# Self-attention's queries and keys projected with tokens along the rows, and spread to pairs of heads by transfers from SBUF to SBUF

### What does this kernel compute?

```python
# x: (4, 256, 256), all float32
x = x + cross_attention(layernorm(x), ctx, ctx, W, bias, mask)   # 4096 keys per batch
y = layernorm(x)
q, k, v = (einsum('bnc,hc->bnh', y, W).reshape(b, n, 16, 16) for W in (Wq, Wk, Wv))
weight = softmax(einsum('bimd,bjmd->bmij', q * 16**-.25, k * 16**-.25))
a = einsum('bmij,bjmd->bimd', weight, v).reshape(b, n, 256)
x = x + einsum('bnh,ch->bnc', a, Wout) + bout
x = x + routed_ffn(layernorm(x), ...)                            # 64 experts, 64 wide
```

### Which lines change?

The projection now takes the weights as the stationary operand, so its output has the 128 features of 8 heads on the partitions and the 256 tokens along the row: `qkT[p, u, part, token]`, u being the half of the heads, part being keys hi, keys lo, queries hi, queries lo. The queries and keys of a head then go to its 64 rows of `kq` by four transfers from SBUF to SBUF of 16 partitions x 2 x 1 KB. That is 32 transfers for each half, 64 for each batch, all issued by SyncE: for batch 0 after the transfers of block 2 of cross-attention's last turn, for batches 1 to 3 in self-attention, where SyncE has three other transfers. The transposes `turn_qk` and `turn_pair` and the copies after them go, `kq` has a second buffer for self-attention, and rounds of scores in `STEPS` come earlier.

```diff
         self.XN = sb("XN", [P, NQ, D])
         self.x_hi = sb("x_hi", [P, DC, SQ], F32R)
         self.x_lo = sb("x_lo", [P, DC, SQ], F32R)
-        self.q4 = [sb("q4", [P, NQ, HEADS, 4, DH], F32R)]
-        self.k4 = [sb("k4", [P, NQ, HEADS, 4, DH], F32R)]
-        kq = sb("kq", [P, self.PAIRS, 2, SQ], F32R)
-        self.kq, self.kT, self.qT = kq, kq[:, :, 0, :], kq[:, :, 1, :]
+        self.qkT = sb("qkT", [P, 2, 4, SQ], F32R)
+        self.kq = [sb("kq", [P, self.PAIRS, 2, SQ], F32R)]
         self.negmax = sb("negmax", [P, NQ, HEADS])
         self.mz = sb("mz", [P, 2, NQ, P], F32R)
         self.mT = sb("mT", [P, 2, SQ], F32R)
...
         self.qkhi_done = sem("qkhi_done")
         self.qklo_done = sem("qklo_done")
         self.vraw_done = sem("vraw_done")
-        self.turned = sem("turned")
-        self.kT_done = sem("kT_done")
-        self.qT_done = sem("qT_done")
-        self.kq_done = sem("kq_done")
+        self.spread = [sem(f"spread{u}") for u in range(2)]
         self.sel_done = sem("sel_done")
         self.smax_done = sem("smax_done")
         self.max_done = sem("max_done")
...
         self.psS2, self.psS = psS2, [psS2[:, n * BANK:(n + 1) * BANK] for n in range(2)]
         self.psX, self.psV, self.psM = psX, psV, psM
-    def fours(self, b):
-        n = 1 if b == 2 else 0
-        return self.q4[n], self.k4[n]
+    def pairs_of(self, b):
+        kq = self.kq[b % 2]
+        return kq[:, :, 0, :], kq[:, :, 1, :]
+    def spread_heads(self, sp, b, u):
+        sp.wait_ge(self.qklo_done, 2 * b + u + 1)
+        DH = self.DH
+        for m in range(8):
+            h = 8 * u + m
+            for a, parts in enumerate((slice(0, 3, 2), slice(1, 4, 2), slice(0, 4, 3), slice(1, 3, 1))):
+                row = self.ROWS * (h % 2) + DH * a
+                sp.dma_start(self.kq[b % 2][row:row + DH, h // 2, :, :].bitcast(F32),
+                             self.qkT[DH * m:DH * (m + 1), u, parts, :].bitcast(F32)).then_inc(self.spread[u], 16)
+    def wait_spread(self, eng, b, u):
+        wait(eng, self.spread[u], 16 * 8 * 4 * (b + 1))
...
         self.nc.vector.tensor_tensor(self.x_lo[:], ps[:].rearrange("p (c q) -> p c q", c=self.DC),
                                      self.x_hi[:].bitcast(F32), ALU.subtract).then_inc(self.xlo_done, 1)
-    def qk_lo_parts(self, dve, b, t, ps):
-        D, DH, HEADS = self.D, self.DH, self.HEADS
-        q4, k4 = self.fours(b)
-        dve.wait_ge(self.qkhi_done, 2 * (self.NQ * b + t) + 2)
-        for half, (x4, hi, slots) in enumerate(((q4, 0, slice(2, 4)), (k4, 0, slice(1, 4, 2)))):
-            src = ps[:, half * D:(half + 1) * D].rearrange("p (h a d) -> p h a d", a=1, d=DH)
-            self.nc.vector.tensor_tensor(x4[:, t, :, slots, :], src.to_broadcast([P, HEADS, 2, DH]),
-                                         x4[:, t, :, hi:hi + 1, :].bitcast(F32).to_broadcast([P, HEADS, 2, DH]),
-                                         ALU.subtract).then_inc(self.qklo_done, 1)
-    def copy_keys(self, dve, b, u):
-        dve.wait_ge(self.turned, self.PAIRS * b + 2 * u + 1)
-        self.nc.vector.tensor_copy(self.kT[:, 2 * u:2 * u + 2, :], self.psS[0].rearrange("p (g k) -> p g k", g=2)
-                                   ).then_inc(self.kT_done, 1)
+    def qk_lo_parts(self, dve, b, u, ps):
+        dve.wait_ge(self.qkhi_done, 2 * b + u + 1)
+        self.nc.vector.tensor_tensor(self.qkT[:, u, 1:4:2, :], ps.rearrange("p (a q) -> p a q", a=2),
+                                     self.qkT[:, u, 0:3:2, :].bitcast(F32), ALU.subtract).then_inc(self.qklo_done, 1)
     def maximum(self, dve, b, h):
...
         act.wait_ge(self.qk_done, self.NQ + 1)
         self.nc.scalar.activation(self.qk_raw[:], ps, ACT.Copy).then_inc(self.qkraw_done, 1)
-    def qk_hi_parts(self, act, b, t, ps):
-        D, DH, HEADS = self.D, self.DH, self.HEADS
-        q4, k4 = self.fours(b)
-        act.wait_ge(self.qk_done, self.NQ * b + t + 1)
-        if b == 1 and t == 0:
+    def qk_hi_parts(self, act, b, u, ps):
+        act.wait_ge(self.qk_done, 2 * b + u + 1)
+        if b == 1 and u == 0:
             act.wait_ge(self.qkraw_done, 1)
-        for half, (x4, slots) in enumerate(((q4, slice(0, 2)), (k4, slice(0, 4, 2)))):
-            src = ps[:, half * D:(half + 1) * D].rearrange("p (h a d) -> p h a d", a=1, d=DH)
-            self.nc.scalar.activation(x4[:, t, :, slots, :], src.to_broadcast([P, HEADS, 2, DH]),
-                                      ACT.Copy).then_inc(self.qkhi_done, 1)
-    def copy_queries(self, act, b, u):
-        act.wait_ge(self.turned, self.PAIRS * b + 2 * u + 2)
-        self.nc.scalar.activation(self.qT[:, 2 * u:2 * u + 2, :], self.psS[1].rearrange("p (g q) -> p g q", g=2),
-                                  ACT.Copy).then_inc(self.qT_done, 1)
-    def copy_pair(self, act, b, g, ps):
-        act.wait_ge(self.turned, self.PAIRS * b + g + 1)
-        self.nc.scalar.activation(self.kq[:, g], ps.rearrange("p (a q) -> p a q", a=2), ACT.Copy).then_inc(self.kq_done, 1)
+        self.wait_spread(act, b - 1, u)
+        self.nc.scalar.activation(self.qkT[:, u, 0:3:2, :], ps.rearrange("p (a q) -> p a q", a=2), ACT.Copy
+                                  ).then_inc(self.qkhi_done, 1)
     def save_values(self, act, b):
         act.wait_ge(self.v_done, b + 1)
...
                 n += 1
         return last
-    def project_qk(self, pe, b, t, ps):
-        pe.wait_ge(self.xlo_done, b + 1)
+    def project_qk(self, pe, b, u, ps):
+        pe.wait_ge(self.xhi_done, b + 1)
         if b == 0:
             pe.wait_ge(self.wlo_done, 1)
-        self.project(t, ps, slice(0, 2 * self.D)).then_inc(self.qk_done, 1)
-    def turn_qk(self, pe, u):
-        if u == 0:
-            pe.wait_ge(self.identr_done, 1)
-        pe.wait_ge(self.qklo_done, 2 * self.NQ)
-        wait(pe, self.max_done, 4 * u)
-        q4, k4 = self.fours(0)
-        for ps, x4 in zip(self.psS, (k4, q4)):
-            for g in range(2):
-                for t in range(self.NQ):
-                    pair = x4[:, t, 4 * u + 2 * g:4 * u + 2 * g + 2].rearrange("p h a d -> p (h a d)")
-                    last = self.nc.tensor.transpose(ps[:, (self.NQ * g + t) * P:(self.NQ * g + t + 1) * P].bitcast(F32R),
-                                                    pair, self.identr[:])
-            last.then_inc(self.turned, 1)
-    def turn_pair(self, pe, b, g, ps):
-        pe.wait_ge(self.qklo_done, 2 * self.NQ * (b + 1))
-        wait(pe, self.kq_done, self.PAIRS * (b - 1) + g)
-        q4, k4 = self.fours(b)
-        for half, x4 in enumerate((k4, q4)):
-            for t in range(self.NQ):
-                pair = x4[:, t, 2 * g:2 * g + 2].rearrange("p h a d -> p (h a d)")
-                n = self.NQ * half + t
-                last = self.nc.tensor.transpose(ps[:, n * P:(n + 1) * P].bitcast(F32R), pair, self.identr[:])
-        last.then_inc(self.turned, 1)
+        if b != 1 and u == 0:
+            pe.wait_ge(self.xlo_done, b + 1)
+        D, SQ = self.D, self.SQ
+        for half, first in enumerate((D + P * u, P * u)):
+            n = 0
+            for w, x in ((self.w_hi, self.x_hi), (self.w_lo, self.x_hi), (self.w_hi, self.x_lo)):
+                if x is self.x_lo:
+                    pe.wait_ge(self.xlo_done, b + 1)
+                for c in range(self.DC):
+                    last = self.nc.tensor.matmul(ps[:, half * SQ:(half + 1) * SQ], w[:, c, first:first + P], x[:, c, :],
+                                                 start=(n == 0), stop=(n == 3 * self.DC - 1), skip_group_check=True)
+                    n += 1
+        last.then_inc(self.qk_done, 1)
     def rows(self, s):
...
     def score(self, pe, b, g):
         SQ = self.SQ
-        if b == 0:
-            pe.wait_ge(self.kT_done, g // 2 + 1)
-            pe.wait_ge(self.qT_done, g // 2 + 1)
-        else:
-            pe.wait_ge(self.kq_done, self.PAIRS * (b - 1) + g + 1)
+        kT, qT = self.pairs_of(b)
+        self.wait_spread(pe, b, g // 4)
+        if b == 0 and g == 0:
+            pe.wait_ge(self.qklo_done, 2)
         wait(pe, self.max_done, self.HEADS * b + 2 * g)
         for t in range(self.NQ):
             for s in range(2):
-                last = self.nc.tensor.matmul(self.psS[s][:, t * SQ:(t + 1) * SQ], self.qT[self.rows(s), g, t * P:(t + 1) * P],
-                                             self.kT[self.rows(s), g, :], start=True, stop=True)
+                last = self.nc.tensor.matmul(self.psS[s][:, t * SQ:(t + 1) * SQ], qT[self.rows(s), g, t * P:(t + 1) * P],
+                                             kT[self.rows(s), g, :], start=True, stop=True)
                 if t == self.NQ - 1:
                     last.then_inc(self.smax_done, 1)
...
-        STEPS = {(0, 0): ("qk0", "qk1"), (0, 1): ("turn0",), (1, 0): ("round0",), (1, 1): ("round2",),
-                 (2, 0): ("turn1",), (3, 0): ("round4",), (3, 1): ("round6",), (4, 0): ("values",),
```

(50 more changed lines are left out.)

### What did one profiled run look like?

The page is one execution under the profiler, slowest core; times in us unless marked ns, Lnnn a source line. Parts: engine busy times, 40 slices in busy tenths (PEclk is TensorE's granted clock), DMA queues, the critical chain, the costliest instruction groups (busy, mean ns, idle before and its releaser), DMA issues. The chain is left out here.

```text
span 643.8 us, 10999 instructions
## 1 busy us (share of the span) xinstructions
PE 618.5 (96%) x3738; PEld 502.5 (78%) x3738; DVE 468.2 (73%) x770; ACT 336.0 (52%) x544; POOL 262.8 (41%) x189
## 2 busy tenths in 40 slices
PE   8989999999999898999988999999999999999997
PEld 6669989998988897777755788887887776777785
DVE  5877786576696777876666598878887345888855
ACT  3477667648775773877764623332232223454552
POOL 3489859968985461100001222122221321343430
PEclk9999999999999999999999999999999999999999
DMA  8766747765753540000001211111112443676622
GB/s 263 249 224 249 265 161 258 254 242 195 249 216 127 187 164 15 24 2 2 1 3 25 66 34 49 49 49 50 33 50 68 150 142 102 211 232 218 228 60 73
DMA packets 33464, 84.31 MB, mean 131 GB/s; under 512 B 5136, under 2 KB 12880, under 8 KB 33424
## 3 DMA queue, kind: packets, MB, share of 16 engines
q1 hardware_dynamic: 33424, 83.78, 38.6%
HBM read 82.45 MB, written 1.31 MB: 130 GB/s over the span
## 5 line engine op out<-in xcount | busy, mean ns | idle before, releaser
L963 POOL TENSOR_TENSOR xa_probs<-xa_probs,xa_mask 128x512 f32<-128x512 f32 x64 | 92.6, 1469 | 38.5 <-ACT xa_probs L673 35.0
L1868 POOL TENSOR_TENSOR fx_w_lo<-fx_w_raw,fx_w_hi 128x512 fp32r<-128x512 f32 x31 | 42.8, 1382 | 141.3 <-ACT fx_w_hi L1813 141.3
L2053 DVE SCALAR_TENSOR_TENSOR ff_G<-ff_psG,ff_bgate,ff_G 128x1024 f32<-128x1024 f32 x32 | 41.1, 1283 | 47.9 <-PE ff_psG L1906 33.1
L1817 ACT ACTIVATE ff_G<-ff_psU,ff_bup 128x1024 f32 (+1 forms) x32 | 35.7, 1116 | 65.3 <-PE ff_psU L1906 65.2
L801 DVE TENSOR_TENSOR xa_pT_lo<-xa_psP,xa_pT_hi 128x512 fp32r<-128x512 f32 x64 | 41.1, 683 | 36.5 <-ACT xa_pT_hi L681 36.4
L968 POOL TENSOR_TENSOR xa_vals_lo<-xa_vals_raw,xa_vals_hi 128x1024 fp32r<-128x1024 f32 x24 | 63.1, 2631 | 5.8 <-ACT xa_vals_hi L663 5.8
L1878 POOL TENSOR_TENSOR ff_d_lo<-ff_d_raw,ff_d_hi 128x256 fp32r<-128x256 f32 x32 | 34.4, 1077 | 65.7 <-ACT ff_d_hi L1824 65.7
L681 ACT ACTIVATE xa_pT_hi<-xa_psP 128x512 fp32r<-128x512 f32 x64 | 34.7, 596 | 46.2 <-PE xa_psP L1025 46.2
L2059 DVE TENSOR_TENSOR ff_h_lo<-ff_G,ff_h_hi 128x1024 fp32r<-128x1024 f32 x32 | 41.6, 1302 | 19.3 <-ACT ff_h_hi L1827 17.4
L1813 ACT ACTIVATE fx_w_hi<-fx_w_raw 128x512 fp32r<-128x512 f32 x31 | 19.6, 632 | 54.0 <-PE ff_psG L1906 35.9
L794 DVE TENSOR_TENSOR split_lo<-xa_keysT_raw,split_hi 128x1024 fp32r<-128x1024 f32 (+1 forms) x30 | 44.6, 1494 | 4.3 <-ACT split_hi L657 2.1
(11 more groups left out here) (384 smaller groups left out, 1569.5 us busy)
## 6 DMA issues: line engine op xcount, KB each, us to landing
xa_mask<-in_mask SPq DMA_DIRECT2D x32, 512.0 KB, 4.2
xa_vals_raw<-in_ctx_ SPq DMA_DIRECT2D x32, 512.0 KB, 3.6
ff_scores<-fs_scratch SPq DMA_DIRECT2D x64, 256.0 KB, 3.3
xa_keysT_raw<-in_ctxT SPq DMA_DIRECT2D x30, 512.0 KB, 3.5
fx_w_raw<-in_up_gate SPq DMA_DIRECT2D x32, 256.0 KB, 2.6
ff_d_raw<-in_down SPq DMA_DIRECT2D x32, 128.0 KB, 2.9
X<-in_x SPq DMA_DIRECT2D x4, 256.0 KB, 7.0
xa_vals_raw<-in_ctxT SPq DMA_DIRECT2D x2, 512.0 KB, 7.6
```

What stands on the lines that cost most here:

```text
L963: nc.gpsimd.tensor_tensor(probs[:, j % 2, q, :], probs[:, j % 2, q, :], mask[:, j % 2, q, :], ALU.mult).then_inc(masked, 1)
L1868: nc.gpsimd.tensor_tensor(w_lo[:, s], w_raw[:, s], w_hi[:, s].bitcast(F32), ALU.subtract).then_inc(wlo_done, 1)
L2053: nc.vector.scalar_tensor_tensor(row(c), psG[:], bgate[:, c:c + 1], row(c), ALU.add, ALU.mult).then_inc(gated, 1)
```

### How long did it take before?

| what | value |
|---|---|
| median of 3 runs | 644.46 us |
| profiled execution, its own time | 645.85 us |
| its span in the trace | 643.8 us |
| TensorE busy | 618.5 us (96%) |
| VectorE, ScalarE, GpSimd busy | 468.2, 336.0, 262.8 us |
| cross-attention's last turn | about 204 to 245 us |
| GpSimd multiplies block 3 of it by its mask | 214.79 us |
| exponentials of self-attention, first and last start | 256.7 and 339.1 us |
| from issue to landing, a mask of 512 KB | 4.2 us (median of 32) |
| from issue to landing, a transfer of 32 KB (`ff_diag`) | 1.8 us |
| DMA engines busy, 265 to 325 us | 0.01 or less |
| TensorE waits in 245 to 345 us, longest sum of one kind | 1.5 us (for ScalarE's exponentials) |

### Faster or slower?

The kernel now needs 19.5% more time.

The kernel takes 770.61 us (median of 4 runs, 768.68 to 773.26) against 644.81 us before beside it: a ratio of 1.1954, 95% interval 1.1932 to 1.1976. It is slower by 125.8 us, well above the forecast of 706 us and its range to 728.

The account below looks back on a forecast made before the run. It took one queue's issuing of 64 transfers per batch, about 31 us, to hold up cross-attention and self-attention: 644.5 + 26 + 41 = 711 us, leaned down to 706, likely 678 to 728 (slower 0.92).

Parts of the forecast that it names:

- two places can't hide it: Cross-attention's mask of context block 3 behind batch 0's spread, and self-attention's batches 1 to 3: 26 and 41 us.
- a transfer starts every 0.48 to 0.50 us whatever it moves: On the one queue, transfers issued back to back start at this spacing, so a batch's 64 take about 31 us.
- the forecast's sum, 711: Whole kernel: 644.5 us before, plus 26 in cross-attention and 41 in self-attention.
- The lean from 711 to 706: Whole kernel: forecast set a little below the sum, in case the small transfers issue at 0.35 us.
- a rival in which small transfers issue faster: Spread transfers on the queue: issued at 0.35 us each, the sum is about +37 us; no chance given.
- cross-attention ends 26 us later: Block 3's mask, behind batch 0's spread, lands at 245.7 us, 31 late; slack and saved transposes leave about 26.
- The 5 us that were taken off for slack and saved transposes: Cross-attention, batch 0: 2 us of slack and 3 us of saved transposes reduce the mask's 31 us delay.
- a cycle of 36 us: Self-attention, batches 1 to 3: low parts come 36 us apart, not 23; about 41 us more in all.
- The step from a train's end to the next one's start: Self-attention: 2 us after the 31 us of transfers, then 3.5 us to the next batch's low parts.
- The transposes are worth 11 to 16 us: TensorE's 128 removed transposes: four start 0.35 us before the next four and last 0.50 us.
- give nothing in the waits: Self-attention, batches 1 to 3: the saved transposes fall into the waits for transfers and gain nothing there.
- The way to the other side: Spread transfers issue in 0.15 us or less, hide behind scoring, transposes' time comes off: about 633 us; faster has chance 0.06.

### Why the direction was right and the size wrong

The main cause of the loss of 125.8 us is the number of transfers: 64 for each batch on one queue that starts one every 0.66 us. With the same bytes in 16 transfers for each batch the kernel took 657.8 us in place of 770.6, and in 8 it took 645.6, the time of before. The clock does not explain self-attention's part of it: with TensorE kept at work in self-attention's waits it took 771.0 us.

- **That the queue's issuing bounds the spread, and that two places can't hide it.** Right. In the trains the DMA engines were busy 25% of the time. With only batch 0 spread in 16 transfers the kernel took 740.5 us, and self-attention's exponentials still spanned 167.8 us: two separate losses, as forecast.
- **The step that failed: a transfer starts every 0.48 to 0.50 us whatever it moves, so 64 take 31 us.** That the size hardly matters held: 0.592 us of the queue for 32 KB, 0.609 for 128 KB, 0.63 for 256 KB. The number did not. It was taken from a few neighbouring loads from DRAM, and these transfers from SBUF to SBUF started every 0.66 us, so a train took 42 us. Four trains, 11 us longer each, make about 43 of the 60 us between the forecast's sum, 711, and the measured time.
- **The lean from 711 to 706, and the range from 678 to 728.** The lean and the low end came from a rival in which small transfers issue faster, every 0.35 us. They issued slower, so it pulled the wrong way, and 17 us above the sum were too few for trains that issue slower. Its sum was off as well: 8.6 us less for each of four trains leaves about 33 us over before, not 37.
- **Batch 0: cross-attention ends 26 us later.** It was 40.7. The mask of block 3 was used at 255.45 us and not 245.7. The train was 11.6 us longer than 31; that it began 1.1 us earlier and that the mask was used 3.5 us after its issue, not 4.2, took some of it back. The 5 us that were taken off for slack and saved transposes did not come either: the delay of the multiplication, 40.7 us, reached the first exponential in full.
- **Batches 1 to 3: a cycle of 36 us from one train's start to the next, 41 us more in all.** The cycles were 50.6 and 51.2 us and the loss 84.7. (The forecast's own terms add up to 105 us against 65, where it wrote 104 against 63; the difference stays at about 40.) The three trains (125.8 us in all, not 93) account for 33 of the difference. The step from a train's end to the next one's start was set at 5 us and took 9, which is 8 more over two cycles: after the last transfer has landed, TensorE scores the fifth pair and only then projects the next batch, at a granted clock of 0.61, and the low parts follow. Some 3 us have no place in this account.
- **The transposes are worth 11 to 16 us, and give nothing in the waits.** The first was too high. The removed ones in self-attention, 96 of 128, priced by putting idle ones back into the kernel with 8 transfers for each batch, cost 5.8 us; at the distance between starts in the timeline, 0.35 us for four, they had made 8.4. The second fits, but was not tried by putting transposes into the kernel with 64 transfers: the gain showed only where the waits for transfers were gone, with 77.0 us from the first to the last exponential against 82.4 before.
- **The way to the other side, 633 us with cheap issuing.** With 8 transfers for each batch it did not come either: the mask behind even a train of 6.5 us cost 5.0 us in cross-attention, and self-attention gave back 5.4.

The trace before held a sign that 0.50 us is no general figure. At the start of the feed-forward block SyncE issues loads from DRAM in a row:

```profile
348.52 0.57 SPq L1759 DMA_DIRECT2D ff_br<-in_router_bias  x1
349.14 0.57 SPq L1759 DMA_DIRECT2D ff_bup<-in_up_bias  x1
349.76 0.42 SPq L1759 DMA_DIRECT2D ff_bgate<-in_gate_bias  x1
350.23 0.43 SPq L1759 DMA_DIRECT2D ff_diag<-in_diag  x1
```

The first three start 0.62 us apart, the next 0.47. At 0.62 us a train would have been set at 40 us.

The Trainium skill, "DMA: Bandwidth & Descriptors", section "Rules for kernel authors", advises to coalesce small transfers and says that under 64 KB one pays mostly overhead. The runs agree: 2 MB in pieces of 32 KB took 42 us with the DMA engines busy 25%, in pieces of 256 KB about 6 us with them busy 84 to 90%.

Left open: why these transfers hold the queue 0.59 us and some loads 0.43. It isn't the bytes, nor the two pieces of each partition (with one run of 2 KB in each, the kernel took 768.1 us and a transfer 0.589). That both ends lie in SBUF is what they share, but that isn't shown to be the reason: two of the loads above held the queue 0.57 us, and the mask from DRAM right behind each kind of train held it 0.58 to 0.61.

### What carries over to other kernels?

Before transposes are traded for transfers, count the transfers and multiply by the distance between the starts of such transfers, measured on ones of the same kind and not on whatever stands next to them in the trace. Then compare the train with the time that it has: here 42 us, against about 19 from the low parts to the scores of the second half of the pairs. Look too at what stands behind the train in the same queue, since a load with two buffers has little slack: 6.5 us of train already cost 5 us. The Trainium skill, "DMA: Bandwidth & Descriptors", section "Rules for kernel authors", warns that an SBUF-side pattern that steps partitions in a later dimension is mis-addressed, so heads that lie on separate partitions can't simply be gathered into one transfer; no run here shows that.

### What was not expected of the hardware?

- A transfer from SBUF to SBUF held SyncE's queue 0.592 us and the next began 0.66 us after its start. Loads from DRAM in a row held it anything from 0.42 to 0.57 us in the trace before. Rows hardly mattered: 16, 64 or 128 partitions took 0.592, 0.609 and 0.63 us.
- The DMA engines' share inside a train rose from 25% with transfers of 32 KB to 79 to 89% with 128 KB and 84 to 90% with 256 KB.
- Landing grew little with size: 2.0 us for 32 KB, 2.4 for 128 KB and 3.0 for 256 KB.
- TensorE's granted clock fell from 1.00 to 0.50, its lower level of 1.2 GHz, in waits in which it was idle, and averaged 0.908 over the changed kernel. Holding it at 1.00 through most of self-attention's waits changed the time by nothing that the runs resolve.
